# Twelve linear-attention layers: the outer products move behind the projection in the step's order

**Trace summary.** The page is one execution under the profiler, slowest core; times in us unless marked ns, Lnnn a source line. Parts: engine busy times, 40 slices in busy tenths (PEclk is TensorE's granted clock), DMA queues, the critical chain, the costliest instruction groups (busy, mean ns, idle before and its releaser), DMA issues. The chain is left out here.

```text
span 2180.7 us, 71723 instructions
## 1 busy us (share of the span) xinstructions
PE 1782.9 (82%) x29315; PEld 1129.2 (52%) x29316; DVE 1330.5 (61%) x2918; ACT 1155.9 (53%) x2338; POOL 1002.4 (46%) x707
## 2 busy tenths in 40 slices
PE   5557777610989999149999999999999999999967
PEld 4435555410778888025555555555555555555545
DVE  7958787750544554665565555555555555556568
ACT  3337776320544543246666666666666666666444
POOL 4510000145000000647777777777777777777521
PEclk9969999755999999569999999999999999999989
DMA  3251000113222221320000000000000000000001
GB/s 115 82 236 63 0 0 0 45 41 125 102 92 82 82 82 44 112 67 3 26 22 8 27 3 27 3 27 27 3 27 3 27 27 3 27 3 3 3 14 47
DMA packets 41111, 94.30 MB, mean 43 GB/s; under 512 B 5980, under 2 KB 23648, under 8 KB 38818
## 3 DMA queue, kind: packets, MB, share of 16 engines
q1 hardware_dynamic: 35700, 77.45, 10.3%
q0 software_dynamic: 4736, 12.85, 1.9%
q10 hardware_dynamic: 432, 0.39, 0.1%
HBM read 58.76 MB, written 31.92 MB: 42 GB/s over the span
## 5 line engine op out<-in xcount | busy, mean ns | idle before, releaser
L1671 PE MATMUL ps_kv<-layer_w_pair,pair 128*128 128x512 f16 x2304 | 562.0, 380 | 1.7 <-issue 1.7
L1497 POOL TENSOR_TENSOR kv_pair<-kv,kv_pair 128x1024 f16<-128x1024 f32 x192 | 409.8, 2134 | 293.0 <-ACT kv_pair L1538 292.9
L1600 DVE SCALAR_TENSOR_TENSOR kv<-ps_kv,kv_b 128x512 f32<-128x512 f32 x384 | 265.0, 690 | 350.4 <-PE ps_kv L1671 348.9
L1671 PEld LDWEIGHTS ps_kv<-layer_w_pair,pair 128*128 128x128 f16 x2304 | 209.7, 98 | 221.5 <-issue 4.5
L1538 ACT ACTIVATE kv_pair<-kv 128x1024 f16<-128x1024 f32 x192 | 201.1, 1047 | 137.1 <-DVE kv L1600 137.0
L130 PE MATMUL ps_q_or_x<-pair,layer_w_pair 128*128 128x392 f16 x1152 | 213.4, 334 | 7.2 <-PEq L1195 7.2
L1508 POOL TENSOR_TENSOR outer_pair<-outer,outer_pair 128x1024 f16<-128x1024 f32 x96 | 204.5, 2130 | 14.3 <-ACT outer_pair L1568 13.7
L130 PE MATMUL ps_q_or_x<-y_pair,layer_w_pair 128*128 128x392 f16 x1152 | 208.1, 331 | 1.2 <-DVE state L1627 1.2
L1545 ACT ACTIVATE state<-state,proj_b 128x392 f32<-128x392 f32 x176 | 99.8, 614 | 162.1 <-DVE state L1627 162.1
L130 PEld LDWEIGHTS ps_q_or_x<-pair,layer_w_pair 128*128 128x128 f16 x1152 | 105.0, 96 | 110.8 <-issue 30.7
L1627 DVE SCALAR_TENSOR_TENSOR state<-ps_q_or_x,state 128x784 f32<-128x784 f32 x96 | 93.6, 975 | 110.1 <-PE ps_q_or_x L130 110.1
(11 more groups left out here) (255 smaller groups left out, 3168.6 us busy)
## 6 DMA issues: line engine op xcount, KB each, us to landing
queue<-zeros SPq DMA_DIRECT2D x21, 512.0 KB, 5.6
patches<-in_patches_dram SPq DMA_DIRECT2D x25, 384.0 KB, 3.1
layer_w_raw<-in_qkv_w_dram SPq DMA_DIRECT2D x12, 768.0 KB, 4.2
expert_w_raw<-in_in_w_dram SPq DMA_DIRECT2D x8, 1024.0 KB, 4.8
expert_w_raw<-in_out_w_dram SPq DMA_DIRECT2D x8, 1024.0 KB, 7.3
x_tile<-queue SPq DMA_DIRECT2D x28, 256.0 KB, 2.8
answers<-y_tile SPq DMA_DIRECT2D x27, 256.0 KB, 2.2
answers<-zeros SPq DMA_DIRECT2D x8, 512.0 KB, 6.4
```

Of the source, the lines that this page charges most:

```text
L1497: pool.tensor_tensor(kv_pair[:, parity, j, LO], kv[:, j], kv_pair[:, parity, j, HI], ALU.subtract).then_inc(kv_split, 1)
L1600: dve.scalar_tensor_tensor(kv[:, j, p % BATCH, :], ps_kv[:, p % 2, :], 1.0 / WS, kv_b[:, s, :], ALU.mult, ALU.add).then_inc(kv_copied, 1)
L1671: mm = pe.matmul(ps_kv[:, p % 2, :], x, w_qkv[:, b, m, D:3 * D], start=(n == 0), stop=(n == len(terms) - 1))
```

**Timings so far.**

| what | value |
|---|---|
| median of 3 runs | 2180.18 us |
| the profiled execution's own time | 2182.67 us |
| its span | 2180.7 us |
| TensorE matmuls busy, whole span | 1782.9 us (82%) |
| VectorE / ScalarE / GpSimd busy | 61% / 53% / 46% |
| TensorE busy in 1400 to 1500 us, in the layers | 97.80 of 100 us, granted clock 1.00 |
| DVE / ACT / POOL busy in that stretch | 57.99 / 64.50 / 73.43 us |
| matmuls of keys and values, line 1671 | 2304, 562.0 us busy, mean 380 ns |
| instruction queue q8, whole span | 197 packets, 3.23 MB |
| instruction queue q8, 1100 to 2000 us | 147 packets, 2.41 MB |

**Computes.**

```python
def _L1_attn_ref(inputs_embeds, Wqkv, bqkv, Wproj, bproj):
    N_LAYER, H = 12, 16
    B, T, C = inputs_embeds.shape          # 64, 49, 256
    D = C // H                             # 16
    scale = 1.0 / np.sqrt(D).astype(np.float32)
    x = inputs_embeds
    for i in range(N_LAYER):
        qkv = x @ Wqkv[i].T + bqkv[i]
        q, k, v = jnp.split(qkv, 3, axis=-1)
        q = q.reshape(B, T, H, D).transpose(0, 2, 1, 3)   # k and v alike
        ...
        att = jnp.einsum('bhqd,bhkd->bhqk', q, k) * scale
        y = jnp.einsum('bhqk,bhkd->bhqd', att, v)
        y = y.transpose(0, 2, 1, 3).reshape(B, T, C)
        x = y @ Wproj[i].T + bproj[i] + x
    return x
```

**Change tried.** In each step TensorE runs the projection ahead of the outer products instead of behind them. The order was queries, kv 0, apply, kv 1, outer products, kv 2, projection, kv 3; it becomes queries, kv 0, apply, kv 1, projection, outer products, kv 2, kv 3. VectorE's order follows: the residual add that reads the projection (`make_x`) comes ahead of the masking of the outer products. No instruction is added or taken away.

```diff
@@ VectorE
                 if third:
                     y_to_lo()
+                if fourth:
+                    make_x()
                 if second:
                     mask_outer()
                 if first:
                     copy_kv(2)
-                if fourth:
-                    make_x()
-                if first:
                     copy_kv(3)
@@ TensorE
                 if first:
                     keys_and_values(1)
+                if fourth:
+                    project()
                 if second:
                     outer_products()
                 if first:
                     keys_and_values(2)
-                if fourth:
-                    project()
-                if first:
                     keys_and_values(3)
```

**After the run.** The edit saved 1.7% of the run time.

The kernel after takes 2144.61 us (median of 4 runs, 2142.94 to 2145.30); the kernel before, in runs on the same chip, 2181.95 us (4 runs, 2178.96 to 2183.74). The ratio is 0.9829, 95% interval 0.9812 to 0.9846. The profiled execution took 2145.30 us, with a span of 2143.6 us.

The account below looks back on a forecast made before the run. TensorE was taken to bound the layers; 28.5 us of stall idle plus 0.18 us hidden in each of some 35 stalls made about 34 us saved, giving 2147 us, 2139 to 2162 with 8 in 10.

Parts of the forecast that it names:

- TensorE bounds the layers and loses its time inside the outer products: In the layers, groups follow directly in unstalled steps; the outer products hold 30.9 us of "issue" idle over the kernel.
- the stalls are an empty instruction stream: Outer products: two groups of 96 matmuls with weight loads, used up within 3.2 us, leave TensorE's instruction stream dry.
- 2.0 us more of distance suffice: Outer products start about 4.3 us after the apply instead of 2.3, past the 3.76 us stall end; the stall should vanish.
- the projection would not wait for VectorE's read of the queries: Projection starts at 1511.42, the read ends at 1510.99: 0.43 us slack expected to hold; otherwise about 2242 us.
- the sum of stalls: Outer products: 28.5 us of idle plus 0.18 us hidden in each of some 35 stalls, about 34 us saved.
- the drain's wait for data: In the drain: about 2.4 of the outer products' 30.9 us idle, not counted as saving.
- The drain was left at no change: The drain: the prediction named no change in its length, only about 2.4 us of wait for data set aside.
- the theory: TensorE's stream: a block of 256 instructions must arrive before the block ahead is used up; about 2.55 us is too little.

**Why the prediction was right.**

The main cause of the gain of 37 us: in the kernel before, TensorE's instruction stream ran dry 44 times, 37 of them inside the second of two groups of 96 small matmuls (the apply, then the outer products), and the change lets these start 4.29 us apart instead of 2.3, so that the next block of 256 instructions is there in time. Two runs show it. With the order of the kernel before, but 27 idle instructions added to each step so that the 256-instruction boundary always fell on a harmless matmul (the 8th of the outer products), the kernel took 2146.29 us, against 2179.45 before and 2144.61 with the change; with the boundary held on a harmful one (the 70th) by 132 more such instructions, issued once, it took 2245.59 us and stalled in 93 of 96 steps (14.5 us of the difference are idle time at the added instructions themselves).

- That TensorE bounds the layers and loses its time inside the outer products: right. Its busy time in a stretch of 900 us of the layers rose from 876.85 to 900.00 us.
- That the stalls are an empty instruction stream: right. It was argued from one stall that began after 56 of 96 matmuls with nothing to wait for. The two runs just named bear it out, and so does the opposite order: with the apply directly ahead of the outer products, the same matmul stopped for 1.81 us instead of 0.82, and the kernel took 2232.81 us.
- That 2.0 us more of distance suffice: right. Even 1.3 us do nearly all: with one more group of keys and values put between them and the projection left behind the outer products, the kernel took 2148.35 us.
- That the projection would not wait for VectorE's read of the queries: right, with 0.34 us to spare where 0.43 had been read.
- The term that was mis-sized is the sum of stalls. It was taken as 28.5 us of idle time and some 35 stalls with 0.18 us hidden in each, 34 us. The trace has 44 stalls: those at the head of the keys and values (4) and in the apply (3) were left out. Their idle time is 31.0 us, and with 44 x 0.18 = 7.9 us hidden the sum is 38.9. The steps gained 41.1 us; the other 2 us are that a step without a stall takes 11.23 us instead of 11.25. The 2.4 us that the forecast set aside as the drain's wait for data were just that: the wait ends 0.10 us behind GpSimd's split of the last keys and values.
- The drain was left at no change. It became 4.2 us longer, since the last outer products stand behind a projection with no other work to cover their masking and splitting (2.5 us of idle time), and since TensorE's granted clock over the drain was 0.83 instead of 0.93 (1.7 us). The two misses nearly cancel: 41.1 - 4.2 = 36.9 us, against 34 us forecast. So the cause was foreseen, but that 2147 us came so near to 2144.61 is in part luck.

**What to carry to other kernels.**

An "issue" idle in the middle of a group of one and the same matmul, where the program has a wait only at the group's head, is not a wait for data. Note the position at which it stands from step to step: if it drifts by a constant number of instructions, count the instructions of a step, and see whether the stalls lie at one place modulo 256. Then keep dense groups of small matmuls apart by long ones: here, from the start of one group to the start of the next, 0.9 and 2.3 us were too little, 3.6 nearly enough and 4.3 enough. Such a time is also a lottery: any edit that adds or drops a few instructions ahead of a loop body shifts the phase, and here the place of the 256-instruction boundary alone was worth over 80 us, so a small change of time after an edit of TensorE's program is no proof of the edit's reason.

**What the runs showed of the hardware that was not expected.**

- From the start of an instruction packet to the moment when a stalled TensorE went on passed 2.2 to 2.9 us in all 44 stalls of the kernel before and in all 93 of the kernel with the boundary held on a harmful matmul (there for instance 1465.13 to 1467.46, 1476.97 to 1479.41, 1488.99 to 1491.37). A block of 256 instructions is used up much faster in small matmuls: 96 of them with their loads, 192 instructions, take 0.90 us.
- The Trainium skill, "Runtime: NRT & Kernel Launch", section "Instruction fetch mechanics", calls the cost of crossing such a boundary mostly hidden. Here it was hidden where long matmuls lay between, and cost from 0.2 us (in the kernel before) to 2.5 us (with the apply directly ahead of the outer products) of idle time where they did not; the measurement decides.
- 27 added wait instructions in each step cost nothing that shows: a step took 11.25 us with them (1459.89 to 1471.14) and 11.25 us before (an apply's start to the next without a stall, 1426.95 to 1438.20). 171 in a row left TensorE idle for 16.0 us, 39 for 1.5 us. This fits a sequencer that runs some way ahead of the matmuls; the 16.0 us may hold block boundaries too, and how they divide stays open.
- A stall can cost clock. After a stall of 1.81 us, in the kernel with the apply directly ahead of the outer products, the granted clock was 0.63 over the next stretch: part of it at the lower level, 1.2 GHz. The keys and values took 2.19 us instead of 1.47 and the projection 3.16 instead of 2.15. After the 0.82 us stall of the kernel before, the same groups kept 1.47 and 2.15. Nor does every long stall cost clock: one step after the stall of 1.81 us came one of 1.82, and behind it the groups kept 1.47 and 2.15. In that kernel the clock fell behind the stalls of 13 steps, each of which lost another 1.4 to 3.0 us. The answer for stretches of the trace with that stall:

```profile
1455.00:1480.00 25.00, 25.00 (x544) 13.78 (x545) 15.05 (x21) 16.85 (x27) 19.35 (x12) 1.00 0.01 3
1484.50:1488.30 3.80, 3.80 (x16) 1.80 (x15) 0.86 (x2) 1.06 (x1) 2.21 (x2) 0.63 0.00 0
```

- Open: with two groups of keys and values between the apply and the outer products, 3.5 us of "issue" idle appeared in four places of the apply, although the apply started 7.7 us after the outer products ahead of it. At one of them the instruction packet began only at 1062.33, and TensorE went on at 1064.68, 2.35 us later as elsewhere; what held the packet back stays open. Open too is why a boundary that fell in the first 42 small matmuls of the outer products mostly brought no stall in the order of before (one came after the 26th). For the 8th matmul the theory has an answer, as 256 instructions back from it lie in the queries and not in the apply, some 5 us earlier (an estimate from the instructions and durations of a step); for the 26th to the 42nd it has none.
